# A column scan without GpSimd, with the rounded copy on ScalarE and the first split ahead of the scan

### Which function is being tuned?

```python
x = x + conv0(ln_c(x)); t = tokens(x)
t = t + ffn0(ln_t(t))                       # last chunk borders the scan
def scan_conv(f):                           # f = ln_c(x), 64 x 512 x 7 x 7
    Wc = conv_w[:, :, 0, 4]                 # 512 x 512
    def step(prev, x_i):
        y = einsum('oc,nch->noh', Wc, prev) + conv_b[None, :, None]
        y = where(y >= 0, y, prelu_a * y)
        cur = y + x_i
        return cur, cur
    # 6 steps over the columns, then 6 steps back over the results
x = x + scan_conv(ln_c(x))
t = t + moe_and_shared_ffn(ln_t(t))         # follows the scan
```

### What was edited?

GpSimd's add moves to VectorE, directly ahead of the combination of the same tile. VectorE's rounded copy of the new column, before in two parts (3 tiles, 1 tile), is one ScalarE copy of all four; the rest is one VectorE subtraction. The pieces of the shared weights, before split at the end of a pair of half-steps, are split between the last combination of a half-1 half-step and its subtraction. The scan weights are loaded after four of the last chunk's up-projections and split at its positions 9 and 12; half 0's first column is split at its end. Half 0 uses PSUM banks 0 to 3 and half 1 banks 4 to 7, before the other way round. The sums of the last chunk's normalisation move from GpSimd to VectorE, its steps are placed around half 0's first two half-steps, and its rows go to bank 7. GpSimd keeps only the normalisation sums after the scan.

```diff
+                if not ahead and f == FT - 1:
+                    act.wait_ge(down_done, c * FT + 7)
+                    nc.scalar.activation(curh[:, 0], cur_of(0, 0), ACT.Copy).then_inc(first_hi, 1)
...
+                if not ahead and f == 9:
+                    split_conv_hi(dve)
+                if not ahead and f == 12:
+                    split_conv_lo(dve)
+                if not ahead and f == FT - 1:
+                    first_lo(dve, 0)
...
     def scan_steps(...):
         for i in range(LEAD):
+            begin(i)
             step(0, i, i + 1, i)
-            begin(i)
+        begin(LEAD)
...
     def scan_bank(half, o):
-        return (1 - half) * CT + o
+        return half * CT + o
...
     def scan_tensor(pe):  # step, after the 12 matmuls of tile o
+                if isinstance(n, int) and n == 1 and o == 1:
+                    ln_spread(pe, N_LAST, LAST_BANK)
         def begin(i):
-            if i == 0:
-                ln_var(pe, N_LAST)
-                ln_spread(pe, N_LAST)
+            if i == 1:
+                ln_mean(pe, N_LAST, LAST_BANK)
+                ln_var(pe, N_LAST, LAST_BANK)
...
     def scan_scalar(act):  # step, after the positive and negative parts
+            act.wait_ge(scan_next, n * CT + CT)
+            nc.scalar.activation(curh[:, half], cur_of(half, w), ACT.Copy).then_inc(scan_hi, 1)
...
     def scan_gpsimd(pool_eng):
-        def step(half, i, w, n):
-            for o in range(CT):
-                pool_eng.wait_ge(prelu_pos, n * CT + (o + 1))
-                p = pos[:, half, o, :]
-                nc.gpsimd.tensor_tensor(p, p, column(S, o, half, w), ALU.add).then_inc(scan_add, 1)
...
     def scan_vector(dve):
+        def step(half, i, w, n, piece=None):
+            for o in range(CT):
+                c = column(S, o, half, w)
+                p = pos[:, o, :]
+                dve.wait_ge(prelu_pos, n * CT + (o + 1))
+                nc.vector.tensor_tensor(p, p, c, ALU.add).then_inc(scan_add, 1)
+                dve.wait_ge(prelu_neg, n * CT + (o + 1))
                 dve.wait_ge(scan_add, n * CT + (o + 1))
+                nc.vector.scalar_tensor_tensor(out=c, in0=neg[:, o, :], scalar=alpha[:, 1:2], in1=p,
+                                               op0=ALU.mult, op1=ALU.add).then_inc(scan_next, 1)
+            if piece is not None:
+                at_slot, slot, loaded = piece
+                dve.wait_ge(sraw_loaded, loaded)
+                shared_piece(at_slot, slot)
...
-            for o in range(CT - 1):
-                next_column(o)
-            dve.wait_ge(scan_sum[half], i * CT + CT)
-            dve.wait_ge(scan_next, n * CT + (CT - 1))
-            parts(m, half, w, 0, CT - 1)
-            next_column(CT - 1)
-            dve.wait_ge(scan_next, n * CT + CT)
-            parts(m + 1, half, w, CT - 1, CT).then_inc(cur_ready[half], 1)
+            dve.wait_ge(scan_hi, n + 1)
+            nc.vector.tensor_tensor(curl[:, half], cur_of(half, w), curh[:, half].bitcast(F32), ALU.subtract
+                                    ).then_inc(cur_ready[half], 1)
         def begin(i):
-            if i == 0:
+            if i == 1:
+                ln_sqtotal(dve, N_LAST, nc.vector)
                 ln_rstd(dve, N_LAST)
-                ln_apply(dve, N_LAST, schunk(NCH - 1))
+            if i == 2:
+                ln_apply(dve, N_LAST, schunk(NCH - 1), LAST_BANK)
                 dve.wait_ge(normed, normed_by(N_LAST))
-                parts(3, 1, 0, 0, CT).then_inc(cur_ready[1], 1)
+                copy(curh[:, 1], cur_of(1, 0)).then_inc(first_hi, 1)
+                first_lo(dve, 1)
...
+        dve.wait_ge(x2_ready, NCH)
+        ln_total(dve, N_LAST, xtiles(NCH - 1), nc.vector)
+        ln_centre(dve, N_LAST, xchunk(NCH - 1), LAST_BANK)
+        scan_steps(dve, step, begin, end)
...
     def shared_sync(sync):
-        sync.wait_ge(up_ready, NCH * FT)
-        sync.dma_start(wraw[:], wc_d).then_inc(wc_loaded, 16)
+        sync.wait_ge(up_ready, NCH * FT - FT + 4)
+        sync.dma_start(wraw, wc_d).then_inc(wc_loaded, 16)
```

More of the change, by code:

```diff
@@ L177, in metaformer_kernel @@
     xlo = at("xlo", 0, [P, CT, TOK], F32R)
[L178 to L184, removed]
+    wraw = at("wraw", oW, [P, CT, 4, C], F32)[:, :, 0]
+    wcs = at("wcs", oW, [P, CT, 4, C], F32R)
+    wch, wcl = wcs[:, :, 1], wcs[:, :, 2]
+    pos = at("pos", oW + 14336, [P, CT, HN], F32)
+    neg = at("neg", oW + 22528, [P, CT, HN], F32)
+    curh = at("curh", oW + 30720, [P, 2, CT, HN], F32R)
+    curl = at("curl", oW + 37888, [P, 2, CT, HN], F32R)
     oG = oS - 49184
@@ L258, in metaformer_kernel, with ln_total @@
     VAR = TC + 8
[L260 to L265, removed]
+    def ln_total(eng, n, src, engine=nc.gpsimd):
+        eng.wait_ge(var_ready, n + 1)
+        engine.tensor_tensor(SQ[:, 0:2, :], src(0, 2), src(2, 4), ALU.add).then_inc(halved, 1)
+        eng.wait_ge(halved, n * 2 + 1)
+        engine.tensor_tensor(SQ[:, 0, :], SQ[:, 0, :], SQ[:, 1, :], ALU.add).then_inc(totalled, 1)
     def ln_mean(pe, n, b=0):
@@ L278, in ln_square, with ln_sqtotal @@
         nc.scalar.activation(SQ[:], D[:], ACT.Square).then_inc(squared, 1)
[L280 to L284, removed]
+    def ln_sqtotal(eng, n, engine=nc.gpsimd):
+        eng.wait_ge(squared, n + 1)
+        engine.tensor_tensor(SQ[:, 0:2, :], SQ[:, 0:2, :], SQ[:, 2:4, :], ALU.add).then_inc(halved, 1)
+        eng.wait_ge(halved, n * 2 + 2)
+        engine.tensor_tensor(SQ[:, 0, :], SQ[:, 0, :], SQ[:, 1, :], ALU.add).then_inc(sq_totalled, 1)
     def ln_var(pe, n, b=0):
@@ L1215, in metaformer_kernel @@
     prelu_pos, prelu_neg = sem("prelu_pos"), sem("prelu_neg")
-    scan_add, scan_next, scan_hi = sem("scan_add"), sem("scan_next"), sem("scan_hi")
+    scan_add, scan_next = sem("scan_add"), sem("scan_next")
+    first_hi, scan_hi = sem("first_hi"), sem("scan_hi")
     xc_kept, d_split = sem("xc_kept"), sem("d_split")
@@ L1220, in metaformer_kernel, with scan_steps @@
     LEAD = 2
-    def scan_steps(eng, step, begin, end, between=lambda part, s: None):
+    def scan_steps(eng, step, begin, end):
         turn = W - 1
         for i in range(LEAD):
+            begin(i)
             step(0, i, i + 1, i)
-            begin(i)
+        begin(LEAD)
         with eng.Fori(0, turn - LEAD) as s:
-            step(1, s, s + 1, s * 2 + LEAD)
+            step(1, s, s + 1, s * 2 + LEAD, (s, s, HALF_LOADED))
             step(0, s + LEAD, s + (LEAD + 1), s * 2 + (LEAD + 1))
-            between(0, s)
         with eng.Fori(0, LEAD) as s:
             n = 2 * (turn - LEAD) + LEAD
-            step(1, s + (turn - LEAD), s + (turn - LEAD + 1), s * 2 + n)
-            step(0, s + turn, s * -1 + (turn - 1), s * 2 + (n + 1))
-            between(1, s)
+            loaded = s * HALF_LOADED + HALF_LOADED
+            step(1, s + (turn - LEAD), s + (turn - LEAD + 1), s * 2 + n, (s * 2 + 4, s * -4 + 4, loaded))
+            step(0, s + turn, s * -1 + (turn - 1), s * 2 + (n + 1), (s * 2 + 5, s * -4 + 5, loaded))
         with eng.Fori(0, turn - LEAD) as s:
             n = 2 * turn + LEAD
-            step(1, s + turn, s * -1 + (turn - 1), s * 2 + n)
+            step(1, s + turn, s * -1 + (turn - 1), s * 2 + n, (s + 8, s + 2, 2 * HALF_LOADED))
             step(0, s + (turn + LEAD), s * -1 + (turn - 1 - LEAD), s * 2 + (n + 1))
-            between(2, s)
         for i in range(STEPS - LEAD, STEPS):
@@ L1245, in scan_steps @@
             step(1, i, STEPS - 1 - i, STEPS + i)
+    HALF_LOADED = 16 * NSW // 2
     N_LAST = 3 * NCH - 1
     ND0 = 3 * NCH
-    DBANK = 7
+    LAST_BANK = 7
+    DBANK = 1
     def scan_bank(half, o):
-        return (1 - half) * CT + o
+        return half * CT + o
     def column(t, o, half, w):
@@ L1276, in end @@
                 ln_mean(pe, ND0, DBANK)
-        ln_mean(pe, N_LAST)
         pe.wait_ge(wc_split, 2)
@@ L1288, in step @@
                 bank = banks[scan_bank(half, o)][:, 0:HN]
-                nc.scalar.activation(pos[:, half, o, :], bank, ACT.Relu, bias=cbias[:, o:o + 1]).then_inc(prelu_pos, 1)
-                nc.scalar.activation(neg[:, half, o, :], bank, ACT.Relu, bias=ncbias[:, o:o + 1], scale=-1.0).then_inc(prelu_neg, 1)
+                nc.scalar.activation(pos[:, o, :], bank, ACT.Relu, bias=cbias[:, o:o + 1]).then_inc(prelu_pos, 1)
+                nc.scalar.activation(neg[:, o, :], bank, ACT.Relu, bias=ncbias[:, o:o + 1], scale=-1.0).then_inc(prelu_neg, 1)
+            if isinstance(i, int) and i == STEPS - 1:
+                return
+            act.wait_ge(scan_next, n * CT + CT)
+            nc.scalar.activation(curh[:, half], cur_of(half, w), ACT.Copy).then_inc(scan_hi, 1)
         def begin(i):
-            if i == 0:
-                ln_std(act, N_LAST, 1)
+            if i == 1:
+                ln_std(act, N_LAST, 1, LAST_BANK)
         def end(i):
@@ L1304, in scan_gpsimd @@
     def scan_gpsimd(pool_eng):
-        def step(half, i, w, n):
-            for o in range(CT):
```

(57 more changed lines are left out.)

### What did one profiled run look like?

One profiled execution on the slowest core, in us unless ns is written; L12 is line 12 of the kernel. 1 busy time (PEld: TensorE's weight loads), 2 busy tenths in 40 slices (PEclk: granted clock), 3 DMA queues, 4 the chain that ended last, 5 costly groups with the idle time before them and its releaser, 6 DMA issues.

```text
span 1898.0 us, 25836 instructions
## 1 busy us (share of the span) xinstructions
PE 1648.8 (87%) x9178; PEld 1582.1 (83%) x9178; DVE 1327.3 (70%) x1792; ACT 455.6 (24%) x710; POOL 438.9 (23%) x290
## 2 busy tenths in 40 slices
PE   3837566789999999677869989999999999999995
PEld 3635445689999999677768989999999999999995
DVE  6999999777777776799986776664544545454453
ACT  2223121223333332243332322321111111101110
POOL 3444444222222221454462322200000000000000
PEclk9857575899999999788878888899999999999998
DMA  7332230000000000100000000012010002110699
GB/s 176 86 86 89 53 109 13 27 1 1 0 0 0 0 0 1 56 17 18 0 1 15 20 18 17 34 40 73 22 44 22 25 20 95 39 35 32 56 111 60
DMA packets 110793, 71.63 MB, mean 38 GB/s; under 512 B 74212, under 2 KB 102806, under 8 KB 110486
## 3 DMA queue, kind: packets, MB, share of 16 engines
q1 hardware_dynamic: 105943, 70.87, 17.7%
q10 hardware_dynamic: 4800, 0.09, 0.2%
HBM read 56.70 MB, written 16.19 MB: 38 GB/s over the span
## 4 chain that ended last, share of the span: by engine, by line
PE 64%; DVE 24%; issue 8%; ACT 1%; POOL 1%; DVEq 0%; ACTq 0%; POOLq 0%
PE bank L1440 32%; PE bank L1112 9%; PE bank L1102 9%; PE bank L1528 4%; PE bank L1265 3%; DVE S L1351 2%; PE bank L1481 2%; DVE curh L341 2%; DVE pool L993 2%; DVE gate L967 1%; DVE D L274 1%; PE bank L731 1%; DVE hh L1629 1%; DVE SQ L330 1%; DVE codes L578 1%
## 5 line engine op out<-in xcount | busy, mean ns | idle before, releaser
L1440 PE MATMUL bank<-xhi,kwl 128*128 (+1 forms) x1024 | 349.5, 341 | 0.0
L1440 PE MATMUL bank<-xlo,kwh 128*128 (+1 forms) x1024 | 348.6, 340 | 0.0
L1440 PE MATMUL bank<-xhi,kwh 128*128 (+1 forms) x1024 | 348.3, 340 | 0.2 <-DVEq L1882 0.2
L1823 DVE TENSOR_TENSOR prod<-sgk,bank 128x392 f32<-128x392 f32 x128 | 72.0, 562 | 267.5 <-ACT sgk L1808 267.5
L1440 PEld LDWEIGHTS bank<-xhi,kwh 128*128 128x128 f32 x1024 | 192.7, 188 | 0.5 <-issue 0.5
L1440 PEld LDWEIGHTS bank<-xlo,kwh 128*128 128x128 f32 x1024 | 192.5, 188 | 0.0
L1440 PEld LDWEIGHTS bank<-xhi,kwl 128*128 128x128 f32 x1024 | 192.2, 188 | 0.0
L1808 ACT ACTIVATE sgk<-bank 128x392 f32<-128x392 f32 x128 | 63.8, 498 | 531.6 <-PE bank L1782 288.9
L1112 PE MATMUL bank<-HH,wq 128*128 128x392 f32 x512 | 184.7, 361 | 7.4 <-DVE HL L1177 7.4
L1102 PE MATMUL bank<-XH,wq 128*128 128x392 f32 x512 | 172.2, 344 | 3.1 <-DVE XH L978 3.1
L1112 PE MATMUL bank<-HL,wq 128*128 128x392 f32 x512 | 174.4, 341 | 0.0
(11 more groups left out here) (206 smaller groups left out, 3564.8 us busy)
## 6 DMA issues: line engine op xcount, KB each, us to landing
cwraw<-in_L_conv_conv_w SPq DMA_DIRECT2D x16, 576.0 KB, 3.9
kraw<-in_L_ffn_w_gate SPq DMA_DIRECT2D x16, 512.0 KB, 3.6
kraw<-in_L_ffn_w_up SPq DMA_DIRECT2D x16, 512.0 KB, 4.6
y_d<-XC SPq DMA_DIRECT2D x8, 784.0 KB, 3.9
fin<-y_d SPq DMA_DIRECT2D x8, 784.0 KB, 8.3
out<-fin SPq DMA_DIRECT2D x32, 196.0 KB, 12.3
X<-in_x SPq DMA_DIRECT2D x12, 392.0 KB, 6.4
raw<-in_L_ffn_up_kernel SPq DMA_DIRECT2D x8, 512.0 KB, 5.5
```

The source lines that it names most:

```text
L1440: mm = nc.tensor.matmul(dst, w(t), v(t), start=t == 0 and k == 0, stop=t == n - 1 and k == 2)
L1823: nc.vector.tensor_tensor(prod[:, f, :], sgk[:, f, :], banks[2 + f][:, 0:TC], ALU.mult).then_inc(k_prod, 1)
```

### What were the times without the change?

| what | value |
|---|---|
| measured time, median of 3 | 1899.2 us (1898.26 to 1900.58) |
| profiled execution, span | 1898.0 us |
| first and last scan matmul start | 773.5 and 984.8 us |
| 789.6 to 986 us: PE, DVE, ACT, POOL busy | 152.99, 182.51, 73.94, 99.99 of 196.40 us |
| granted clock there | 0.84 of full speed |
| 870 to 960 us: DVE busy | 86.94 of 90.00 us |

### What did the forecast say?

VectorE was taken to bound the scan: 20 half-steps at 7.6 instead of about 8.6 us save some 20 us, less 4 us at the start, giving -16 us, 1883 us; between 1868 and 1894 in 8 of 10 cases.

### Did it help?

About level: a run takes 0.45% more time than it did.

The changed kernel takes 1908.41 us (median of 9 runs, 1903.85 to 1913.03) against 1900.15 us (9 runs, 1897.42 to 1901.71). The ratio is 1.0045, with an interval of 1.0034 to 1.0056. The profiled executions of this text span 1898.0 us before and 1906.6 us after.

A forecast was written before the change was run, and what follows sets the result against it.

The forecast's parts named there:

- VectorE bounds the scan: Mid-scan, 870 to 960 us of the profile before: VectorE 97% busy, 8.2 us for each half-step.
- TensorE keeps up: Scan half-step: TensorE needs 5.4 us at full clock, 10.2 at half clock, so at mean clock 0.84 it does not bound.
- GpSimd's adds slow VectorE: Scan: PReLU combination takes 843 ns beside GpSimd's 1030 ns adds; three took 1.50 us where GpSimd was quiet.
- The copy takes about 1.0 us: Scan half-step: VectorE's wait for ScalarE's copy of 896 elements, estimated from 1517 ns for 1568; weight pieces hide in it.
- A half-step of 7.6 us: Scan after the change: pairs 4.5 us, copy wait 1.0, subtraction 1.8, together 7.3, taken as 7.6 for TensorE's half-clock stretches.
- The 0.3 us added for TensorE's half-clock stretches: Scan half-step: raised from 7.3 to 7.6 us because TensorE's half-clock stretches would at times reach through.
- 8.6 us a half-step before: Scan before the change: about 8.6 us each, so 20 half-steps at 7.6 us save some 20 us.
- The start loses 4 us: Scan start: first column at about 762 us, but half 1's first split at about 798 instead of 794.4 us.
- The closing part stays: Closing normalisation: claimed to stay as before, with no gain or loss in the sum.
- The way to the other side: Scan: add and combination cost 1.5 instead of 1.1 us, copy wait fully exposed; 9 us half-step, about 1911 us; slower 0.08.

### Why was the prediction wrong?

The forecast was 1883 us, 16 us faster; measured was 1908.4 us, 8.3 us slower. The main cause is ScalarE's rounded copy of the strided column: 1.93 us long where 1.0 was forecast, in a wait that VectorE sits out in each of the half-steps. VectorE was 97% busy in mid-scan before; after, it and this copy in turn set the scan's pace. With ScalarE's copy reading contiguous elements instead (of another tile, so that the scan computes other numbers) it took 0.95 us and the kernel 1887.9 us, 20.5 us less than changed and 11.4 us less than the kernel before in the same series. The second cause of the slower kernel is the order at the start: with the normalisation finished first, the scan ended 9.3 us sooner and the kernel took 4.7 us less.

- **VectorE bounds the scan: right before, half right after.** After the change its subtractions still follow each other at an even 8.5 us while TensorE waits for them. But VectorE itself is busy for only 70.9 of 90 us; what bounds the scan is VectorE's work plus the wait for ScalarE's copy. The small products behind "TensorE keeps up" are 5.3 and 10.1 us, not 5.4 and 10.2, which changes nothing.
- **GpSimd's adds slow VectorE: right in kind.** The combination fell from 843 to 648 ns. But with the copy put back on VectorE the half-step was 8.15 us, that of the kernel before, and the kernel took 1900.6 us. Four adds of 0.57 us ate all that the missing contention and the copy in one piece gave, so the change could only gain by what it took off VectorE.
- **The copy takes about 1.0 us: the step that failed.** It was scaled from a copy of 1568 contiguous elements (1517 ns). The column has a stride of 7, and each element then costs ScalarE about 2.1 ns (1927 / 896) instead of 1.06 (953 / 896 with contiguous elements). VectorE does the same strided copy in 0.96 to 1.10 us. So the change replaced 1 us of VectorE's own work by 2.0 us of waiting, and the weight pieces hid only about half of it, in the half-steps that had one. The Trainium skill, Advanced Engine Details and Errata, "SBUF Cachelines", says that 16-byte lines give full performance only where at least two accesses hit one line. With 28 bytes between elements no two neighbours do, and ScalarE's doubled time agrees; VectorE's copy and subtraction also cost 1.7 times as much an element with the stride as without.
- **A half-step of 7.6 us: mis-sized by the copy.** It came out at 8.54 us: without a weight piece, 4.75 us for the four pairs of add and combination instead of 4.5, 2.0 us of wait instead of 1.0, and 1.77 us for the subtraction instead of 1.8. With the contiguous copy it was 7.54 us. The 0.3 us added for TensorE's half-clock stretches was not needed, since VectorE did not wait for TensorE in mid-scan; that the contiguous half-step still met 7.6 us is luck, as the longer pairs took its place.
- **8.6 us a half-step before: too high.** The forecast gives no row for it, and its own 8.2 us for mid-scan speaks against it. Between like subtractions the kernel before takes 8.15 us. Twenty half-steps at 7.6 us would then have saved 11 us, not 20, and with nothing else changed the forecast would have been about 1892 us.
- **The start loses 4 us: right in sign, too small.** The first column went to TensorE at 764.7 us, not 762, and half 1's first split ends 9.7 us later than before. The normalised rows are written 13 us after the reciprocal, behind half 0's second half-step with its 1.9 us of copy. Written ahead of it, half 1's split ended at 792.3 instead of 804.0 us and the kernel took 1903.7 us.
- **The closing part stays: right for its work, not for its time.** From the last subtraction of the scan to the next stage's first unbroken run of matmuls passed 249.5 us before and 244.1 us after. Three chunks in it took 6.1 us less, at a mean clock of 0.91 to 0.95 instead of 0.86. They hide part of the loss: 15.0 us at the scan's end, 8.6 us over the span.
- **The way to the other side** named 9 us a half-step and 1911 us, by pairs of 1.5 us and a fully exposed copy. The pairs took 1.2 us, near the forecast; the copy was exposed in full where no piece was split and by half where one was. That 1911 lies near the measured time comes from a copy twice as long as thought, where this way had longer pairs and a copy of 1.0 us.

By size, over twenty half-steps, the longer half-step makes 19 us of the miss (8.54 for 7.6, nearly all of it the copy), the half-step before 9 us (8.15 for 8.6) and the start 6 us: 34 us, where the scan's end came 31 us later than forecast (15.0 us late for 16 early). The higher clock behind it brings that down to 25 us in the kernel's time.

Why the clock was higher in those chunks was not tried. It differs between kernels whose work there is the same: mean clocks of 0.86 in all three with the contiguous copy, 0.90, 0.86 and 0.86 with the other start order.

### What carries over to other kernels?

Scale a copy or an add by a row of the same engine and the same access pattern, not by element count: at a stride of 7 an element cost 1.7 to 2.0 times as much as a contiguous one, on ScalarE and on VectorE. The same strided copy took ScalarE twice as long as VectorE. When work moves off the busiest engine, and that engine needs the result before it can go on, its length there is compared with the length here plus what can fill the wait. Compare half-steps between like instructions in mid-stage. Where two chains share an engine, try letting what starts the second chain go ahead of the first one's next step; here it brought the scan's end 9.3 us forward.

### What had not been expected of the hardware

- ScalarE read 896 fp32 elements at a stride of 28 bytes in 1.81 to 2.02 us, contiguous ones in 0.95 us. VectorE's single-source copy of the same strided elements took 0.96 to 1.10 us with GpSimd idle, and of 1568 contiguous ones mostly 0.98 us (0.62 ns each).
- VectorE's subtraction with one strided source took 1.77 us for 896 elements (1.98 ns each), with both sources contiguous 1.78 us for 1568 (1.14 ns each).
- With the other start order 9.3 us were saved ahead of a stage with the same instructions, and 4.7 us of them in the kernel's time: three chunks behind took 111.3 instead of 107.1 us, at a lower mean clock. A gain or loss in one stage can be counted only with the clock of the next.
